# A decoder layer's linear attention: numerator and denominator computed transposed, with the key-value sums as the stationary operand

## The chip, the cores and the metric

One Trainium2 chip, one of its cores. The metric is the device time of one execution in microseconds. The kernel before took 568.69 us, the median of three runs (567.56 to 572.29).

## The reference, cut to what matters

A post-norm decoder layer on 32 tiles (sequences) of 128 tokens by 256 channels: linear attention on x, softmax attention on a context, a ternary gated FFN, a layer norm after each. The change lies in the first part. Per tile, with H = 16 heads of d = 16 channels and m = 64 random features:

```python
proj = einsum('bhld,md->bhlm', x, orf) / d_k ** 0.25          # x is q or k, split into heads
norm = sum(x * x, axis=-1, keepdims=True) / (2.0 * sqrt(d_k))
phi  = (exp(proj - norm) + EPS) / sqrt(m)                      # EPS = 1e-6
kv   = einsum('bhlm,bhld->bhmd', k_phi, v)
ksum = sum(k_phi, axis=2)
num  = einsum('bhlm,bhmd->bhld', q_phi, kv)
den  = einsum('bhlm,bhm->bhl', q_phi, ksum)
out  = (num / den[..., None])                                  # heads joined, then @ Wo.T + bo
```

## The kernel before, in words

A tile t of 128 tokens sits on the 128 partitions and passes through some hundred named steps. The kernel is a software pipeline written out by hand. Each engine has a function `iteration(i, par)` that lists its steps with a lag: `go(step, i, par, lag)` runs the step for tile i - lag. Iteration i of every engine goes through the same 32 tiles at lags 0 to 10, so some ten tiles are in flight. An engine takes its list strictly in the order written; a step first waits for its producers (`wait(eng, name, t, off)` waits until step `name` has been done for tile t + off) and at its end raises its own semaphore in `done`. A step that waits holds up all that stands behind it on its engine. Iterations 0 to 13 are unrolled, then a loop takes two at a time, and ten more unrolled iterations drain the pipeline: 42 in all.

The steps that the change and the prediction touch:

- Query features. `phq0`, `phq1` (TensorE, lag 3) make the features' exponents with features on the partitions and tokens along the free dimension; `ephq0`, `ephq1` (ScalarE, lag 3, L578 to L584) apply exp and write `phq`, 8 pairs of heads x 128 tokens, that is 128 x 1024 in float32.
- Key-value sums. `kvs` (TensorE) and `vsm`, `kve` (VectorE) make kvT, `kvp` (TensorE, lag 3, L1137) transposes it into a PSUM bank, and `kvm_` (VectorE, lag 3, L816) copies it to `kvm` through a block mask, with 17 columns for each head: 16 values and the key sum.
- `nump` (TensorE, lag 3, the last step of an iteration, L1146) has one matmul that adds epsilon times the column sums and 8 matmuls, one for each pair of heads, with phq[:, k] stationary and 34 columns of kvm moving. Tokens come out on the partitions. A float32 matmul shows in the trace as two instructions.
- `rd` and `at` (VectorE, lag 4, L825 and L830) take the reciprocal of the 16 denominators of a token and multiply. `aTp` (TensorE, L1155) transposes the result in two halves, `aT` (ScalarE, L594) copies it to `attT`, `wo` (TensorE, L1163) projects it.
- First layer norm, lag 5: `y1` (VectorE) makes the statistics, `rs1` (GpSimd, four small instructions, L436) the factors, `x1_` (ScalarE, L558) applies them. `x1_` also waits for `ya2` of lag 7 (GpSimd, L418), because x1 has two buffers. Then `x1Tp` (TensorE), `x1T_` (ScalarE), `tm` (TensorE), `thi` (ScalarE), `tlo` (VectorE).
- Between `x1Tp` and `tm` TensorE's list holds `mTp`, `u1`, `dn` and `vm`. After `thi` ScalarE's list holds `ot_`, `x2_`, `p0`, `p1`, `xT_`. `x2_` releases `am` on VectorE, and after `am` VectorE has only short steps until the next iteration, which begins with `nlo`, `rd`, then `y3`, `sd`, `sg`, `y1`, `at`, `m0`.
- Softmax maxima and FFN gate: `m0` (VectorE, lag 6, two reductions, L869) reads the bank that `g0` (TensorE, lag 8) overwrites, so `g0` waits for `m0`; `th0` (ScalarE, L640) waits for `g0`, and `ephq0` stands right behind `th0` in ScalarE's list. `th1` stands behind `x1_`; `gl1` on VectorE waits for it.
- GpSimd's list: xqf (8), lo (2), hq1 (9), hq0 (9), rs1 (5), ya2 (7), rs3 (10), rs2 (7), xhi, xlo (0), xb (4), chi (4), nf (1), clo (4), each with its lag.

Eight PSUM banks are shared by all of it, and six DMA transposes and copies per tile go through SyncE's queue.

Of the kernel before, what the change touches and what calls it, by code (L numbers as in the profile page):

```python
# [12 lines left out]
P = 128  # L13
# [17 lines left out]
def decoder_kernel(nc: bass.Bass, x, ctx_in, Wq, bq, Wk, bk, Wv, bv, Wo, bo, orf,  # L31
# [4 lines left out]
    with ExitStack() as stack:  # L36
# [6 lines left out]
        def sem(name):  # L43
# [9 lines left out]
        kvmask = sb("kvmask", [P, PAIRS, 2, DV])  # L53
        epsc = sb("epsc", [P, P])
# [132 lines left out]
        at_num = pb[4][:, 0:H * DV]  # L187
# [5 lines left out]
        at_aT = pb[6][:, 0:256]  # L193
# [48 lines left out]
        def wait_ahead(eng, t, *producers):  # L242

            counts = [t + off + 1 for _, off in producers]
            counts = [v if isinstance(v, int) else eng.to_reg(v) for v in counts]
            eng.wait_ge(ids, 3)
            for (name, _), v in zip(producers, counts):
                if not isinstance(v, int) or v > 0:
                    eng.wait_ge(done[name], v)  # L250
# [104 lines left out]
        def _(pool):  # L355
# [5 lines left out]
            g.memset(kvmask[:, :, :, :], 1.0).then_inc(zeroed, 1)  # L361
# [4 lines left out]
            g.memset(epsc[:, :], PHI_EPS).then_inc(zeroed, 1)  # L366
# [8 lines left out]
            pool.wait_ge(zeroed, 18)  # L375
            for m in (idf, idh, idb):
                g.affine_select(out=m[:, :], in_=m[:, :], **eye).then_inc(ids, 1)
            g.memset(ctxv[:, :, :, DK:DV], 1.0).then_inc(masks, 1)
            g.memset(vv[:, :, :, DK:DV], 1.0).then_inc(masks, 1)
            g.affine_select(out=mask8[:, :], in_=mask8[:, :], compare_op=ALU.is_ge, fill=0.0, base=0,  # L380
                            pattern=[[-DK, 8]], channel_multiplier=1).then_inc(masks, 1)
            g.affine_select(out=kvmask[:, :, :, :], in_=kvmask[:, :, :, :], compare_op=ALU.is_ge, fill=0.0, base=0,
                            pattern=[[0, PAIRS], [-64, 2], [0, DV]], channel_multiplier=1).then_inc(masks, 1)

            g.memset(pkC[:, :, 2, 0:1], 1.0).then_inc(masks, 1)
            pool.wait_ge(masks, 5)
            g.affine_select(out=mask8[:, :], in_=mask8[:, :], compare_op=ALU.is_ge, fill=0.0, base=DK - 1,
                            pattern=[[DK, 8]], channel_multiplier=-1).then_inc(masks, 1)
            g.affine_select(out=kvmask[:, :, :, :], in_=kvmask[:, :, :, :], compare_op=ALU.is_ge, fill=0.0, base=63,
                            pattern=[[0, PAIRS], [64, 2], [0, DV]], channel_multiplier=-1).then_inc(masks, 1)  # L390
            pool.wait_ge(masks, 7)
            pool.wait_ge(b_in, 64)

            def xhi(t, par):

                landed(pool, x_in, t, par)
                wait(pool, "xTp", t, -1)
                g.tensor_tensor(xpk[:, 0, :], xs[:, par, :], onesf[:, 0:1].to_broadcast([P, D]),
                                ALU.mult).then_inc(done["xhi"], 1)
# [49 lines left out]
            def chi(t, par):  # L449

                landed(pool, c_in, t, par)
                wait_moved(pool, "cT", t, par, -1)
                c3 = cs[:, par, :].rearrange("p (h d) -> p h d", h=H)
                g.tensor_tensor(pkC[:, :, 0:2, :], c3.unsqueeze(2).to_broadcast([P, H, 2, DK]),
                                onesf[:, 0:1].unsqueeze(2).unsqueeze(3).to_broadcast([P, H, 2, DK]),
                                ALU.mult).then_inc(done["chi"], 1)
# [6 lines left out]
            def xqf(t, par):  # L463

                wait(pool, "qnt", t)
                g.tensor_tensor(xq[:, par, :], xm[:, par, :], nmagic[:, :].to_broadcast([P, D]),  # L466
                                ALU.add).then_inc(done["xqf"], 1)

            def hq0(t, par):
                wait(pool, "hm0", t)  # L470
                g.tensor_tensor(hq[:, 0, :], hm[:, 0, :], nmagic[:, :].to_broadcast([P, 512]),
                                ALU.add).then_inc(done["hq0"], 1)

            def hq1(t, par):
                wait(pool, "hm1", t)
                g.tensor_tensor(hq[:, 1, :], hm[:, 1, :], nmagic[:, :].to_broadcast([P, 512]),  # L476
                                ALU.add).then_inc(done["hq1"], 1)

            def iteration(i, par):
# [3 lines left out]
                go(hq0, i, par, 9)  # L483
                go(rs1, i, par, 5)
# [13 lines left out]
        def _(act):  # L498
# [95 lines left out]
            def aT(t, par):  # L594
                wait(act, "aTp", t)
                copy(attT[:, :, :], at_aT.rearrange("p (c t) -> p c t", c=2), "aT")
# [61 lines left out]
            def iteration(i, par):  # L658
# [12 lines left out]
                go(aT, i, par, 4)  # L671
# [4 lines left out]
                go(thi, i, par, 5)  # L676
                go(ot_, i, par, 10)
# [8 lines left out]
        def _(dve):  # L686
# [7 lines left out]
            dve.wait_ge(masks, 7)  # L694
# [121 lines left out]
            def kvm_(t, par):  # L816

                wait(dve, "kvp", t)
                v.tensor_tensor(kvm[:, :, :, :],
                                at_kv.rearrange("p (c e) -> p c e", e=32)[:, :, 0:DV].unsqueeze(2).to_broadcast(  # L820
                                    [P, PAIRS, 2, DV]), kvmask[:, :, :, :], ALU.mult).then_inc(done["kvm"], 1)

            heads = at_num.rearrange("p (h d) -> p h d", h=H)

            def rd(t, par):  # L825

                wait(dve, "nump", t)
# [526 lines left out]
```

## Time and profile before

| | |
|---|---|
| median of 3 runs | 568.69 us (567.56 to 572.29) |
| the profiled execution's own time | 565.91 us |
| its span, first to last instruction | 564.2 us |
| TensorE matmul busy | 486.1 us (86%) |
| VectorE busy | 472.4 us (84%) |
| ScalarE busy | 411.2 us (73%) |
| GpSimd busy | 387.6 us (69%) |
| mean granted TensorE clock | 0.943 |
| chain that ended last, by engine | TensorE 60%, VectorE 12%, DMA 9%, ScalarE 7% |

How to read it. In the trace PE is TensorE's matmuls (PEld its weight loads), DVE is VectorE, ACT ScalarE, POOL GpSimd, SP SyncE. L1151 is line 1151 of the kernel. A line names the instruction of a step: L828 is `rd`, L865 and L866 are the two reductions of `m0` or `m1`, L576 is any of the feature exponentials, L555 any normalisation on ScalarE, L511 any ScalarE copy. Matmuls overlap and their ends are modelled, so a busy TensorE is not TensorE at its peak. Instructions of one engine overlap slightly too: the start of one to the start of the next is some 0.05 to 0.12 us less than a duration.

### The profile page before, as it was taken

To read this page: it belongs to the slowest core of one execution; us is meant where nothing else is said; L and a number is where in the kernel's file an instruction comes from. 1 tells how busy PE (TensorE), PEld (TensorE's weight loads), DVE (VectorE), ACT (ScalarE), POOL (GpSimd) and SP (SyncE) were. 2 spreads that over 40 slices of the span, in tenths; PEclk is the share of its full clock that TensorE was granted. 3 is DMA by queue.
4 is the path that set the end of the run, shared out by engine and by line. 5 is a ranking of instruction groups with operands and counts; after the bars stand their busy time and mean duration, and the time that the engine had idled before them with its cause. 6 is when DMAs were issued, how large, how long until landed. Compare 5 with 4: busy or idle time off the path is not lost.

```text
span 564.2 us, 17426 instructions
## 1 busy us (share of the span) xinstructions
PE 486.1 (86%) x5932; PEld 345.5 (61%) x5990; DVE 472.4 (84%) x1380; ACT 411.2 (73%) x811; POOL 387.6 (69%) x768
## 2 busy tenths in 40 slices
PE   3056999999999998999999999999999998977651
PEld 2034766677667676777777777777777776654320
DVE  0784565889999998999999999999999998998671
ACT  0226667778888887888888888888888887867531
POOL 7032665677777777788777777788788876665432
PEclk9576999999999999999999999999999999998765
DMA  5604776566877775556565656566555587473111
GB/s 142 221 0 82 138 133 110 87 122 122 135 131 133 132 125 110 125 124 131 117 130 120 130 118 130 119 129 124 121 125 123 124 124 122 87 113 67 41 45 37
DMA packets 192649, 64.14 MB, mean 114 GB/s; under 512 B 172384, under 2 KB 192352, under 8 KB 192608
## 3 DMA queue, kind: packets, MB, share of 16 engines
q1 hardware_dynamic: 190080, 60.46, 55.3%
q10 hardware_dynamic: 2528, 3.15, 1.7%
q8 instruction: 24, 0.39, 0.3%
q14 instruction: 17, 0.14, 0.1%
HBM read 17.31 MB, written 4.19 MB: 38 GB/s over the span
## 4 chain that ended last, share of the span: by engine, by line
PE 60%; DVE 12%; DMA 9%; ACT 7%; issue 4%; SPq 4%; POOL 4%; ACTq 0%; POOLq 0%; DVEq 0%
PE bank L1084 9%; PE bank L1151 8%; PE bank L1274 5%; DMA hqT<-hq 5%; PE bank L1244 5%; PE bank L1297 4%; PE bank L1167 3%; PE bank L1104 3%; PE bank L1149 3%; PE bank L1133 2%; PE bank L1099 2%; PE bank L1181 2%; PE bank L1261 2%; DMA tT<-nmT 2%; PE bank L1224 1%
## 5 line engine op out<-in xcount | busy, mean ns | idle before, releaser
L1084 PE MATMUL bank<-wq_hi,xT 128*128 128x512 f16 (+1 forms) x256 | 71.7, 336 | 0.9 <-ACT xT L511 0.7
L1151 PEld LDWEIGHTS bank<-kvm,phq 128*128 128x128 f32 x512 | 62.2, 192 | 2.5
L1151 PE MATMUL bank<-kvm,phq 128*128 128x34 f32 x512 | 59.8, 272 | 0.0
L416 POOL TENSOR_TENSOR pkA<-qk,pkA 128x512 f16<-128x512 f32 x32 | 37.6, 1176 | 31.7 <-ACT pkA L511 31.6
L466 POOL TENSOR_TENSOR xq<-xm,nmagic 128x256 bf16<-128x256 f32 x32 | 19.6, 613 | 51.5 <-DVE xm L911 51.5
L430 POOL TENSOR_TENSOR rs<-ve,mhalf 128x1 f32<-128x1 f32 x96 | 52.9, 552 | 0.0
L865 DVE TENSOR_REDUCE negm<-bank 128x4 f16<-128x512 f32 x64 | 43.8, 685 | 8.6 <-PE bank L1200 8.5
L555 ACT ACTIVATE x<-y,nmr,rs 128x256 f32<-128x256 f32 x64 | 38.3, 599 | 11.1 <-DVE y L976 9.7
L915 DVE SCALAR_TENSOR_TENSOR g<-th,bank 128x512 f32<-128x512 f32 x64 | 43.2, 676 | 3.7 <-ACT th L643 3.6
L1244 PE MATMUL bank<-pT,ctxv 128*32 128x128 f32 x1024 | 42.4, 284 | 4.5 <-ACT pT L620 4.3
L511 ACT ACTIVATE pkT<-bank 128x512 f16<-128x512 f32 x32 | 19.1, 597 | 37.0 <-PE bank L1181 37.0
L1297 PE MATMUL bank<-downT,hqT 128*128 128x256 bf16 x256 | 34.6, 280 | 12.8 <-DMA hqT<-hq 12.8
L866 DVE TENSOR_REDUCE negm<-bank 128x4 f16<-128x512 f32 x64 | 43.5, 680 | 0.0
L922 DVE TENSOR_REDUCE hmax<-hh 128x1 f32<-128x512 f32 x64 | 43.2, 676 | 0.0
L1084 PE MATMUL bank<-wq_lo,xT 128*128 128x256 f16 (+1 forms) x128 | 42.8, 334 | 0.0
L576 ACT ACTIVATE phq<-bank 128x512 f32<-128x512 f32 x64 | 38.0, 593 | 5.7 <-PE bank L1099 5.7
L576 ACT ACTIVATE phk<-bank 128x512 f32<-128x512 f32 x64 | 39.4, 622 | 3.2 <-PE bank L1104 3.2
L919 DVE TENSOR_TENSOR hh<-g,bank 128x512 f32<-128x512 f32 x64 | 40.9, 679 | 0.0
L619 ACT ACTIVATE pT<-bank 128x512 f32<-128x512 f32 x64 | 37.6, 588 | 4.1 <-PE bank L1225 4.1
L1297 PEld LDWEIGHTS bank<-downT,hqT 128*128 128x128 bf16 x256 | 24.2, 100 | 26.4 <-DMA hqT<-hq 18.2
L476 POOL TENSOR_TENSOR hq<-hm,nmagic 128x512 bf16<-128x512 f32 x32 | 33.3, 1042 | 8.4 <-ACT hm L655 8.4
L837 DVE BATCH_NORM_STATS2 st<-y 128x6 f32<-128x256 f32 x96 | 38.7, 403 | 0.0
(180 smaller groups left out, 1611.5 us busy)
## 6 DMA issues: line engine op xcount, KB each, us to landing
xs<-in_x_dram SPq DMA_DIRECT2D x32, 128.0 KB, 2.5
xr<-in_x_dram SPq DMA_DIRECT2D x32, 128.0 KB, 2.2
cs<-in_ctx_dram SPq DMA_DIRECT2D x32, 128.0 KB, 2.2
out_dram<-ot SPq DMA_DIRECT2D x32, 128.0 KB, 1.9
ffn_ld<-in_L_ffn_w_gate_dram ACTq DMA_DIRECT2D x1, 1024.0 KB, 5.5
ffn_ld<-in_L_ffn_w_up_dram ACTq DMA_DIRECT2D x1, 1024.0 KB, 8.7
ffn_ld<-in_L_ffn_w_down_dram ACTq DMA_DIRECT2D x1, 1024.0 KB, 10.5
pkAT<-pkA SPq DMA_TRANSPOSE x64, 3.2
```

The source lines that it names most:

```text
L430: g.tensor_tensor(rs[n - 1][:, :], ve[n - 1][:, :], mhalf[:, :], ALU.pow).then_inc(done[f"pw{n}"], 1)
L576: sc.activation(o, i.rearrange("p (c t) -> p c t", c=parts), ACT.Exp, scale=0.5).then_inc(done[name], 1)
L837: v.bn_stats(st[n - 1][:, :], y[n - 1][:, par, :]).then_inc(done[f"stats{n}"], 1)
L865: v.tensor_reduce(negm[:, 0, cols], even.rearrange("p (c t) -> p c t", c=4), AX, ALU.max, negate=True)
L866: v.tensor_reduce(negm[:, 1, cols], odd.rearrange("p (c t) -> p c t", c=4), AX, ALU.max, negate=True).then_inc(done[name], 1)
L915: v.scalar_tensor_tensor(g1[:, n, :], th[:, n, :], 1.0, gate, ALU.add, ALU.mult).then_inc(done[f"gl{n}"], 1)
L919: v.tensor_tensor(hh[:, n, :], g1[:, n, :], up, ALU.mult).then_inc(done[f"hu{n}"], 1)
L922: v.tensor_reduce(hmax2[:, n:n + 1], hh[:, n, :], AX, ALU.max, apply_absolute_value=True).then_inc(done[f"hh{n}"], 1)
L1084: last = T.matmul(o, xT[:, 2 * part + c, :], w[:, c, cols], start=(n == 0), stop=(n == 5))
L1151: last = T.matmul(at_num[:, 2 * DV * k:2 * DV * (k + 1)], phq[:, par, k, :], kvm[:, k, :, :].rearrange("p h d -> p (h d)"), start=False, s ...
L1244: last = T.matmul(at_pv[32 * j:32 * j + 32, q * P:(q + 1) * P], ctxv[:, par, h, :], pT[:, grp, odd, k, :], start=True, stop=True)
L1297: last = T.matmul(at_dn, hqT[:, k, :], downT[:, k, :], start=(k == 0), stop=(k == 7))
```

## The change

TensorE's operands are swapped. `kvm` now holds for each pair of heads a 128 x 32 stationary block for the values and a second one for the denominators (the ones column of `vv` is widened to 16 columns, so the key sum comes 16 times), and 16 matmuls move the 128 tokens of phq[:, k] past them. Four pairs fill the four column groups of 32. The result has channels on the partitions and tokens along the free dimension: 256 columns of numerators and 256 of denominators, one full bank. `rd` takes the reciprocal of 128 x 256 elements, `at` multiplies and writes `attT` directly; `aTp` and `aT` are gone, and `wo` waits for `at`. `kvm_` moves from VectorE's list to ScalarE's, as two copies of 64 partitions; the off-diagonal blocks stay zero from the setup. Epsilon is added to `phq` itself by a new step `phe` (GpSimd, lag 3, 128 x 1024 in float32, in place), placed between `hq0` and `rs1`; `nump` waits for it too. Five GpSimd steps (`xhi`, `chi`, `xqf`, `hq0`, `hq1`) turn from `tensor_tensor` with a broadcast constant into `tensor_scalar` with immediates. `dn` waits for `ephq1` of the tile six later where it waited for `aT`.

```diff
...
-        kvm = sb("kvm", [P, PAIRS, 2, DV])
-        rden = sb("rden", [P, H])
-        att = sb("att", [P, H, DK])
+        kvm = sb("kvm", [P, 2, PAIRS, 2, DK])
+        rden = sb("rden", [P, 2, P])
...
-        at_num = pb[4][:, 0:H * DV]
+        at_num = pb[4][:, :]
...
-        def wait_ahead(eng, t, *producers):
+        def wait_ahead(eng, t, *producers, queues=()):
 
 
             counts = [t + off + 1 for _, off in producers]
             counts = [v if isinstance(v, int) else eng.to_reg(v) for v in counts]
+            bytes_in = [v if isinstance(v, int) else eng.to_reg(v) for _, v in queues]
             eng.wait_ge(ids, 3)
+            for (semaphore, _), v in zip(queues, bytes_in):
+                if not isinstance(v, int) or v > 0:
+                    eng.wait_ge(semaphore, v)
             for (name, _), v in zip(producers, counts):
                 if not isinstance(v, int) or v > 0:
                     eng.wait_ge(done[name], v)
...
-            g.memset(kvmask[:, :, :, :], 1.0).then_inc(zeroed, 1)
+            g.memset(kvm[:, :, :, :, :], 0.0).then_inc(zeroed, 1)
...
-            g.memset(vv[:, :, :, DK:DV], 1.0).then_inc(masks, 1)
+            g.memset(vv[:, :, :, DK:32], 1.0).then_inc(masks, 1)
...
             def xhi(t, par):
 
-                landed(pool, x_in, t, par)
-                wait(pool, "xTp", t, -1)
-                g.tensor_tensor(xpk[:, 0, :], xs[:, par, :], onesf[:, 0:1].to_broadcast([P, D]),
-                                ALU.mult).then_inc(done["xhi"], 1)
+                wait_ahead(pool, t, ("xTp", -1), queues=((x_in[par], t * 8 - par * 8 + 16),))
+                g.tensor_scalar(xpk[:, 0, :], xs[:, par, :], 1.0, 0.0, ALU.mult, ALU.add).then_inc(done["xhi"], 1)
...
+            def phe(t, par):
+                wait_ahead(pool, t, ("ephq1", 0), ("ephq0", 0))
+                g.tensor_scalar(phq[:, par, :, :], phq[:, par, :, :], PHI_EPS, 1.0, ALU.add, ALU.mult).then_inc(
+                    done["phe"], 1)
...
             def chi(t, par):
 
-                landed(pool, c_in, t, par)
-                wait_moved(pool, "cT", t, par, -1)
+                before = (par - 1) % 2
+                wait_ahead(pool, t, queues=((c_in[par], t * 8 - par * 8 + 16),
+                                            (moved["cT"][before], (t - 1 - before) * 8 + 16)))
                 c3 = cs[:, par, :].rearrange("p (h d) -> p h d", h=H)
-                g.tensor_tensor(pkC[:, :, 0:2, :], c3.unsqueeze(2).to_broadcast([P, H, 2, DK]),
-                                onesf[:, 0:1].unsqueeze(2).unsqueeze(3).to_broadcast([P, H, 2, DK]),
-                                ALU.mult).then_inc(done["chi"], 1)
+                g.tensor_scalar(pkC[:, :, 0:2, :], c3.unsqueeze(2).to_broadcast([P, H, 2, DK]), 1.0, 0.0,
+                                ALU.mult, ALU.add).then_inc(done["chi"], 1)
...
-                wait(pool, "qnt", t)
-                g.tensor_tensor(xq[:, par, :], xm[:, par, :], nmagic[:, :].to_broadcast([P, D]),
-                                ALU.add).then_inc(done["xqf"], 1)
+                wait_ahead(pool, t, ("qnt", 0))
+                g.tensor_scalar(xq[:, par, :], xm[:, par, :], 1.0, -MAGIC, ALU.mult, ALU.add).then_inc(done["xqf"], 1)
 
             def hq0(t, par):
-                wait(pool, "hm0", t)
-                g.tensor_tensor(hq[:, 0, :], hm[:, 0, :], nmagic[:, :].to_broadcast([P, 512]),
-                                ALU.add).then_inc(done["hq0"], 1)
+                wait_ahead(pool, t, ("hm0", 0))
+                g.tensor_scalar(hq[:, 0, :], hm[:, 0, :], 1.0, -MAGIC, ALU.mult, ALU.add).then_inc(done["hq0"], 1)
 
             def hq1(t, par):
-                wait(pool, "hm1", t)
-                g.tensor_tensor(hq[:, 1, :], hm[:, 1, :], nmagic[:, :].to_broadcast([P, 512]),
-                                ALU.add).then_inc(done["hq1"], 1)
+                wait_ahead(pool, t, ("hm1", 0))
+                g.tensor_scalar(hq[:, 1, :], hm[:, 1, :], 1.0, -MAGIC, ALU.mult, ALU.add).then_inc(done["hq1"], 1)
 
             def iteration(i, par):
                 go(xqf, i, par, 8)
                 go(lo, i, par, 2)
                 go(hq1, i, par, 9)
                 go(hq0, i, par, 9)
+                go(phe, i, par, 3)
                 go(rs1, i, par, 5)
                 go(ya2, i, par, 7)
...
-            def aT(t, par):
-                wait(act, "aTp", t)
-                copy(attT[:, :, :], at_aT.rearrange("p (c t) -> p c t", c=2), "aT")
+            def kvm_(t, par):
+
+                wait(act, "kvp", t)
+                for e in range(2):
+                    half = slice(64 * e, 64 * e + 64)
+                    last = sc.activation(kvm[half, :, :, e, :],
+                                         at_kv[half, :].rearrange("p (c n d) -> p n c d", n=2, d=DK), ACT.Copy)
+                last.then_inc(done["kvm"], 1)
...
-                go(aT, i, par, 4)
                 go(vh, i, par, 6)
                 go(x1T_, i, par, 5)
                 go(mT, i, par, 6)
                 go(sq, i, par, 1)
                 go(thi, i, par, 5)
+                go(kvm_, i, par, 3)
                 go(ot_, i, par, 10)
...
-            def kvm_(t, par):
-
-                wait(dve, "kvp", t)
-                v.tensor_tensor(kvm[:, :, :, :],
-                                at_kv.rearrange("p (c e) -> p c e", e=32)[:, :, 0:DV].unsqueeze(2).to_broadcast(
-                                    [P, PAIRS, 2, DV]), kvmask[:, :, :, :], ALU.mult).then_inc(done["kvm"], 1)
-
-            heads = at_num.rearrange("p (h d) -> p h d", h=H)
-
             def rd(t, par):
 
                 wait(dve, "nump", t)
-                v.reciprocal(rden[:, :], heads[:, :, DK]).then_inc(done["rd"], 1)
+                v.reciprocal(rden[:, :, :], at_num[:, 2 * P:].rearrange("p (g t) -> p g t", g=2)).then_inc(done["rd"], 1)
 
             def at(t, par):
                 wait(dve, "rd", t)
-                v.tensor_tensor(att[:, :, :], heads[:, :, 0:DK],
-                                rden[:, :].unsqueeze(2).to_broadcast([P, H, DK]), ALU.mult).then_inc(done["at"], 1)
+                v.tensor_tensor(attT[:, :, :], at_num[:, 0:2 * P].rearrange("p (g t) -> p g t", g=2), rden[:, :, :],
+                                ALU.mult).then_inc(done["at"], 1)
...
                 go(v_, i, par, 1)
-                go(kvm_, i, par, 3)
                 go(ad3, i, par, 9)
...
             def nump(t, par):
 
                 wait(pe, "kvm", t)
-                T.matmul(at_num, epsc[:, :], kvm[:, :, :, :].rearrange("p c h d -> p (c h d)"), start=True, stop=False)
-                for k in range(PAIRS):
-                    last = T.matmul(at_num[:, 2 * DV * k:2 * DV * (k + 1)], phq[:, par, k, :],
-                                    kvm[:, k, :, :].rearrange("p h d -> p (h d)"), start=False, stop=(k == PAIRS - 1))
+                wait(pe, "phe", t)
+                for n in range(2):
+                    for k in range(PAIRS):
+                        j, at0 = k % 4, 2 * P * n + P * (k // 4)
+                        last = T.matmul(at_num[32 * j:32 * j + 32, at0:at0 + P],
+                                        kvm[:, n, k, :, :].rearrange("p e d -> p (e d)"), phq[:, par, k, :],
+                                        start=True, stop=True)
                 last.then_inc(done["nump"], 1)
 
-            def aTp(t, par):
+            def wo(t, par):
                 wait(pe, "at", t)
-                wait(pe, "ephq1", t, 1)
-                av = att[:, :, :].rearrange("p h d -> p (h d)")
-                for k in range(2):
-                    last = T.transpose(at_aT[:, k * P:(k + 1) * P], av[:, k * P:(k + 1) * P], idf[:, :])
-                last.then_inc(done["aTp"], 1)
-
-            def wo(t, par):
-                wait(pe, "aT", t)
                 wait(pe, "gl1", t, -4)
...
-                wait(pe, "aT", t, 5)
+                wait(pe, "ephq1", t, 6)
...
                 go(kvs, i, par, 3)
-                go(aTp, i, par, 4)
                 go(g1_, i, par, 8)
```

## Rows read from the trace of the kernel before

**Rows 1.** Instruction groups (line, engine, operation, shapes, count | busy us, mean ns | idle before): TensorE.
```profile
L1151 PE MATMUL bank<-kvm,phq 128*128 128x34 f32 x512 | 59.8, 272 | 0.0
...
L1244 PE MATMUL bank<-pT,ctxv 128*32 128x128 f32 x1024 | 42.4, 284 | 4.5 <-ACT pT L620 4.3 <-PE bank L1244 0.2
...
L1149 PE MATMUL bank<-kvm,epsc 128*128 128x272 f32 x64 | 23.1, 443 | 0.3 <-DVE kvm L819 0.3
...
L1160 PE MATMUL bank<-idf,att 128*128 128x128 f32 x64 | 13.9, 300 | 0.0
```

**Rows 2.** Stretches, in the order of the header: busy us (count) of each engine, clock, DMA.
```profile
300.00:350.00 50.00, 49.31 (x610) 36.27 (x615) 47.99 (x145) 42.36 (x88) 40.46 (x79) 1.00 0.56 116
```

**Rows 3.** Timeline of VectorE (start us, duration us): `rd` of tiles 4 and 31.
```profile
100.13 0.26 DVE L828 RECIPROCAL rden<-bank 128x16 f32<-128x16 f32 x1 [0.25 <-PE bank L1151]
...
494.96 0.26 DVE L828 RECIPROCAL rden<-bank 128x16 f32<-128x16 f32 x1 [0.60 <-PE bank L1151]
```

**Rows 4.** Instruction groups: VectorE, the reciprocals and the masked copy.
```profile
L819 DVE TENSOR_TENSOR kvm<-bank,kvmask 128x272 f32<-128x272 f32 x32 | 13.8, 432 | 3.0 <-PE bank L1142 3.0
...
L828 DVE RECIPROCAL rden<-bank 128x16 f32<-128x16 f32 x32 | 8.2, 255 | 9.7 <-PE bank L1151 9.7
...
L902 DVE RECIPROCAL arec<-acl 128x1 f32<-128x1 f32 x32 | 5.0, 155 | 0.0
```

**Rows 5.** Instruction groups: GpSimd's arithmetic and memset, and the ScalarE copy that goes.
```profile
L471 POOL TENSOR_TENSOR hq<-hm,nmagic 128x512 bf16<-128x512 f32 x32 | 33.3, 1042 | 0.8 <-ACT hm L650 0.8
...
L511 ACT ACTIVATE attT<-bank 128x256 f32<-128x256 f32 x32 | 12.0, 376 | 0.4 <-PE bank L1160 0.4
...
L364 POOL MEMSET ctxv<- 128x1024 f32 x1 | 1.0, 952 | 0.0
```

**Rows 6.** Timeline of VectorE in one steady iteration: `rd`, end of `m0`, `am`, next `rd`.
```profile
278.38 0.25 DVE L828 RECIPROCAL rden<-bank 128x16 f32<-128x16 f32 x1
...
281.05 0.68 DVE L866 TENSOR_REDUCE negm<-bank 128x4 f16<-128x512 f32 x1
...
290.63 0.41 DVE L892 TENSOR_REDUCE amax<-x 128x1 f32<-128x256 f32 x1
...
292.65 0.26 DVE L828 RECIPROCAL rden<-bank 128x16 f32<-128x16 f32 x1 [0.17 <-PE bank L1151]
```

**Rows 7.** Timeline of ScalarE in that iteration: `hi`, `th0`, `ephq0`, `thi`, `ot_`.
```profile
277.81 1.08 ACT L511 ACTIVATE pkA<-qk 128x1024 f16<-128x1024 f32 x1
...
283.26 0.69 ACT L643 ACTIVATE th<-bank,sgate 128x512 f32<-128x512 f32 x1 [0.44 <-PE bank L1274]
283.85 0.59 ACT L576 ACTIVATE phq<-bank 128x512 f32<-128x512 f32 x1
...
288.22 0.60 ACT L511 ACTIVATE pkT<-bank 128x512 f16<-128x512 f32 x1 [1.12 <-PE bank L1181]
288.71 0.59 ACT L555 ACTIVATE ot<-y,nmr,rs 128x256 f32<-128x256 f32 x1
```

**Rows 8.** Timeline of GpSimd in that iteration: `lo`, first of `rs1`, `ya2`.
```profile
278.97 1.17 POOL L416 TENSOR_TENSOR pkA<-qk,pkA 128x512 f16<-128x512 f32 x1 [0.58 <-ACT pkA L511]
...
282.07 0.20 POOL L425 TENSOR_TENSOR ve<-mv,lneps 128x1 f32<-128x1 f32 x1
...
283.23 0.74 POOL L420 TENSOR_TENSOR y<-ox,x 128x256 f32<-128x256 f32 x1
```

**Rows 9.** Timeline of TensorE in that iteration: `x1Tp`.
```profile
285.34 0.38 PE L1174 MATMUL bank<-idf,x 128*128 128x128 f32 x2
```

**Rows 10.** Chain of waits near the end (start us, us, what): `m0` to `th0`.
```profile
484.75 0.61 DVE negm L866
485.37 0.35 issue
485.72 0.39 PE bank L1274
486.13 0.69 ACT th L643
```

**Rows 11.** Stretches near the end, columns as in rows 2.
```profile
490.00:507.00 17.00, 12.79 (x154) 9.42 (x157) 15.85 (x50) 11.55 (x24) 10.79 (x23) 1.00 0.60 84
507.00:511.00 4.00, 3.84 (x54) 2.39 (x52) 2.73 (x10) 3.01 (x6) 3.10 (x6) 0.57 0.53 113
```

More of the change, by code:

```diff
@@ L52, in decoder_kernel @@
         maskhi = sb("maskhi", [P, 2])
-        kvmask = sb("kvmask", [P, PAIRS, 2, DV])
-        epsc = sb("epsc", [P, P])
         onesf = sb("onesf", [P, P])
@@ L192, in decoder_kernel @@
         at_phq1 = pb[6][:, :]
-        at_aT = pb[6][:, 0:256]
         at_dn = pb[6][:, 0:256]
@@ L365, in _ @@
             g.memset(negm[:, :, :], 0.0).then_inc(zeroed, 1)
-            g.memset(epsc[:, :], PHI_EPS).then_inc(zeroed, 1)
             g.memset(onesf[:, :], 1.0).then_inc(zeroed, 1)
@@ L374, in _ @@
             g.memset(vv[:, :, :, :], 0.0).then_inc(zeroed, 1)
-            pool.wait_ge(zeroed, 18)
+            pool.wait_ge(zeroed, 17)
             for m in (idf, idh, idb):
@@ L378, in _ @@
             g.memset(ctxv[:, :, :, DK:DV], 1.0).then_inc(masks, 1)
-            g.memset(vv[:, :, :, DK:DV], 1.0).then_inc(masks, 1)
+            g.memset(vv[:, :, :, DK:32], 1.0).then_inc(masks, 1)
             g.affine_select(out=mask8[:, :], in_=mask8[:, :], compare_op=ALU.is_ge, fill=0.0, base=0,
                             pattern=[[-DK, 8]], channel_multiplier=1).then_inc(masks, 1)
-            g.affine_select(out=kvmask[:, :, :, :], in_=kvmask[:, :, :, :], compare_op=ALU.is_ge, fill=0.0, base=0,
-                            pattern=[[0, PAIRS], [-64, 2], [0, DV]], channel_multiplier=1).then_inc(masks, 1)
             g.memset(pkC[:, :, 2, 0:1], 1.0).then_inc(masks, 1)
-            pool.wait_ge(masks, 5)
+            pool.wait_ge(masks, 4)
             g.affine_select(out=mask8[:, :], in_=mask8[:, :], compare_op=ALU.is_ge, fill=0.0, base=DK - 1,
                             pattern=[[DK, 8]], channel_multiplier=-1).then_inc(masks, 1)
-            g.affine_select(out=kvmask[:, :, :, :], in_=kvmask[:, :, :, :], compare_op=ALU.is_ge, fill=0.0, base=63,
-                            pattern=[[0, PAIRS], [64, 2], [0, DV]], channel_multiplier=-1).then_inc(masks, 1)
-            pool.wait_ge(masks, 7)
+            pool.wait_ge(masks, 5)
             pool.wait_ge(b_in, 64)
             def xhi(t, par):
-                landed(pool, x_in, t, par)
-                wait(pool, "xTp", t, -1)
-                g.tensor_tensor(xpk[:, 0, :], xs[:, par, :], onesf[:, 0:1].to_broadcast([P, D]),
-                                ALU.mult).then_inc(done["xhi"], 1)
+                wait_ahead(pool, t, ("xTp", -1), queues=((x_in[par], t * 8 - par * 8 + 16),))
+                g.tensor_scalar(xpk[:, 0, :], xs[:, par, :], 1.0, 0.0, ALU.mult, ALU.add).then_inc(done["xhi"], 1)
             def xlo(t, par):
@@ L693, in _ @@
             v.tensor_copy(xwv_rep[:, :, :], xw_ld[:, 2, :].unsqueeze(1).to_broadcast([DK, 8, DK])).then_inc(rep, 1)
-            dve.wait_ge(masks, 7)
+            dve.wait_ge(masks, 5)
             v.tensor_reduce(mask2[:, :], mask8[:, :].rearrange("p (s h) -> p h s", h=2), AX, ALU.add).then_inc(prep, 1)
@@ L1038, in _ @@
             pe.wait_ge(rep, 6)
-            pe.wait_ge(masks, 7)
+            pe.wait_ge(masks, 5)
             def ffn_means():
```

2 rows, old and new, of the table done are left out of this document.

## The prediction

> **What bounds the kernel now.** I read the busy time by stretch first. In 50 us of the steady part TensorE is busy for 49.31 and VectorE for 47.99, ScalarE and GpSimd for 42.36 and 40.46 [rows 2]: two engines are full, TensorE by a nose. Then the pace. `rd` of tile 4 starts at 100.13 and of tile 31 at 494.96 [rows 3], 394.83 us for 27 iterations, 14.62 us each (14.27 in the one iteration of [rows 6], as the looped iterations alternate). The groups of instructions say what the change may take from each engine, and the timelines of one iteration [rows 6 to 9] what waits for what. The last view decides here: engines work through lists in a fixed order, and a step put into a list with a late producer holds all that stands behind it.
>
> **TensorE.** Out go the pair matmuls (59.8 us), the epsilon matmul (23.1) and the two transposes (13.9) [rows 1]: 96.8 us, 3.02 a tile. In come 16 float32 matmuls a tile with 32 stationary and 128 moving columns. The kernel has exactly this form in its attention-weighted sums, 16 a tile, for 42.4 us [rows 1], 1.32 a tile. TensorE saves 1.7 us a tile. That form's mean is 284 ns for 1024 instructions, so its low sum rests on the four column groups working side by side; if the new ones didn't, they could cost several us a tile, but operands and column order are alike. That would be the change not doing what it says: in the loop below TensorE would be late with `nump`, for more than the 1.7 us; I give it nothing of its own.
>
> **VectorE.** `kvm_` leaves: 0.43 us. `at` keeps its 256 elements. `rd` grows from 16 to 256 elements per partition. The trace has reciprocals of one element at 155 ns and of 16 at 255 [rows 4]: 100 ns for 15 elements, 6.7 ns each, so 255 + 240 x 6.67 = 1855 ns. The low end takes the 100 ns for something else (the short one reads SBUF, the long one PSUM) and prices `rd` like the 272-element copy, 0.43 us. The high end lets the slope be a quarter steeper, 8.3 ns or 2.25 us, since the two rows differ in memory and stride; how much that hides is my estimate. I take 1.86, because the slope is that of the same instruction; VectorE gains 1.60 and loses 0.43, net +1.17 us a tile. The trace shows more than one cycle an element, but by its slope fewer than eight.
>
> **ScalarE.** `aT` leaves with 0.38 us, two half-partition copies of the same 256 elements come, 0.38 each [rows 5], less the overlap of 0.11 seen between successive copies (288.22 to 288.71 for 0.60 [rows 7]): 0.54 us. By load that is nothing, 42.36 of 50. By place it is not: they stand between `thi` and `ot_`, so `ot_`, `x2_`, `p0`, `p1` and `xT_` come 0.54 later.
>
> **GpSimd.** `phe` handles 1024 elements. Between what ends? Below, the memset of 1024 float32 elements, 0.95 us; above, twice the 512-element `tensor_tensor` of 1.04, 2.08 us [rows 5]. It reads one operand, so I take 1.0, near the memset. The five steps turned to `tensor_scalar` save, by the same ends, between nothing and half of their time; GpSimd had slack, and what is saved before `phe` is spent waiting for it. Only in the last iterations, where `xqf`, `hq1` and `hq0` stand alone in the chain, may 1 or 2 us come back.
>
> **Where phe waits.** It stands before `rs1`, `ya2`, `rs3` and `rs2`, and needs `ephq0` of the same iteration. Now `rs1` starts at 282.07 [rows 8]; `ephq0` starts at 283.85 and takes 0.59 [rows 7], until 284.44. So all four come later, and with `rs1` and `ya2` late `x1_` is, and behind `x1_` in their lists `th1`, `x1T_` and the copies on ScalarE, and on TensorE all from `x1Tp` on (`u1`, `dn`, `vm`, `tm`, `wo`, `nump`). The late work ends in `rd` and `m0` of the next iteration, and `m0` releases `g0`, `th0` and, behind it, `ephq0`. That closes a loop which must be walked once per iteration. Its length, from `rd` to the next `rd`:
> - `rd` to the start of `m0`'s second reduction, 281.05 - 278.38 = 2.67 [rows 6], plus 1.60 for the reciprocal: 4.27.
> - From there to `th0`, 486.13 - 484.75 = 1.38 [rows 10]; `th0` to `ephq0` 0.59, `ephq0` 0.59 [rows 7]: 2.56.
> - Hand-off to GpSimd 0.08 (`hi` ends at 277.81 + 1.08, `lo` starts at 278.97 [rows 7, 8]) and `phe` 1.00: 1.08.
> - `rs1` and `ya2`, 282.07 to 283.97 [rows 8]: 1.90.
> - Hand-off 0.08 and `x1_` 0.60 (of a normalisation's 0.59 [rows 7]), hand-off 0.05: 0.73.
> - `x1Tp` to `thi` through `mTp`, `u1`, `dn`, `vm`, `tm`, 288.22 - 285.34 [rows 7, 9]: 2.88.
> - `thi` to `ot_` 0.49 [rows 7], `kvm_` 0.54, `ot_` to `x2_` 0.49, `x2_` 0.60, hand-off 0.05: 2.17.
> - `am` to the next `rd`, 2.02 less the wait of 0.17 [rows 6]: 1.85.
>
> Sum 17.44 us against 14.62, +2.82. VectorE by load would need only 14.62 less its idle share of 4% (0.59), plus 1.17: 15.20. So the loop leads, and TensorE's saving falls off the critical path. The loop holds while tiles stand at its lags, `rd` of tile 4 to that of tile 31: 27 x 2.82 = 76 us. Iterations before have no gate yet, and GpSimd's late `rs1` may add 2 or 3; the last give back about as much. The profiled execution took 565.9 us, 2.8 under the median of the runs; 568.7 + 76 is 645, and I take 643, since some hand-offs overlap. The other moved items: `kvm_` leaves VectorE's list ahead of `ad3`, which gets earlier; `dn`'s new wait is for something done earlier in its iteration; the setup's masks go where weights are still loading. I cost all three at nothing; without cover each is under 0.5 us an iteration.
>
> **Rivals.**
> 1. VectorE alone is the bound: `ephq0` comes early enough, because TensorE has 1.7 us to spare, that `phe` doesn't hold `rs1`. Then (15.20 - 14.62) x 27 = 16, with some waits 20: 588. For it: VectorE is the fullest engine after the change. Against: `ephq0` stands behind `th0`, which waits for VectorE's `m0`, not for TensorE's load.
> 2. Faster: the reciprocal costs about its old 0.25 plus 0.15, and GpSimd's wait costs nothing. VectorE would need 14.03 + 0.15 - 0.43 = 13.75, with waits 14.0, TensorE less: 27 x 0.6 = 16 us, 552. It decides at a reciprocal under about 0.8 us and, above all, at a loop shorter than 14.6, which asks 2.8 us out of the sum.
> 3. The loop stands and the reciprocal is cheap (0.43): 17.44 - 1.43 = 16.0, 606 to 615 as other paths close in; I say 612. The other way, with `rd` at its high end of 2.25 us, 17.83 and 654.
> 4. TensorE's clock falls. With 13 us of work in 17.4 it is busy for 75%. A stretch like that exists: 12.79 of 17.00 us at a granted clock of 1.00, but the next 4 us show 0.57, on the way between its levels of 2.4 and 1.2 GHz, after a lull [rows 11]. If half of the iterations ran their 2.9 us of transposes and matmuls in the loop at half speed, 27 x 1.45 = 39: 682.
>
> **How the numbers follow.** Chances: my loop with `rd` and `phe` near my prices 0.66, the same with the reciprocal at its high end 0.10, with a cheap one 0.04, VectorE alone 0.07, clock 0.06, faster 0.04, no change (0.03; gains and waits cancel). The own ends of the loop are 16.0 and 17.44 + 1.08 (`phe` at 2.08) + 0.4. The range leaves out the last cases on either side: 610 to 670. Slower by over 1% (about what can be told from no change) 0.93, within 1% 0.03, faster 0.04.
>
> **What would show it.** `phe`'s group: about 1000 ns, and ScalarE's phq as what ended GpSimd's idle time before it, 2 to 4 us an iteration. `rden` near 1850 ns. Steady iterations of 17.4 us. TensorE idle by some 2 us before the transposes of x1, waiting for ScalarE's x1; TensorE and VectorE both busy for 80 to 90%. If GpSimd never idles before `phe`, or the pace is 15.2, the loop was wrong.

## The result, and the profile after

The changed kernel takes 679.8 us, the median of four runs (678.4 to 681.6), against 569.4 for the kernel before: ratio 1.194, 95% interval 1.188 to 1.200. I forecast 643 and a range up to 670. The direction and the main mechanism (a loop across the engines) were right. The size was not, 110 us more instead of 74, because one mechanism, a lower TensorE clock, stood outside my sum.

The page of the kernel after, its heads and the groups that answer to [rows 1, 4, 5]; columns as there.
```profile
span 676.7 us, 18420 instructions
...
PE 484.3 (72%) x6374; PEld 310.3 (46%) x6374; DVE 508.5 (75%) x1348; ACT 422.9 (63%) x843; POOL 367.8 (54%) x797
...
ACT 29%; PE 26%; DVE 17%; POOL 13%; issue 10%; DMA 3%; SPq 1%; ACTq 1%; POOLq 0%; DVEq 0%
...
L551 ACT ACTIVATE x<-y,nmr,rs 128x256 f32<-128x256 f32 x64 | 38.0, 594 | 103.1 <-POOL y L418 91.4
...
L409 POOL TENSOR_SCALAR phq<-phq 128x1024 f32<-128x1024 f32 x32 | 33.4, 1044 | 91.2 <-ACT phq L572 91.2
...
L1160 PE MATMUL bank<-idf,x 128*128 128x128 f32 x64 | 14.8, 316 | 82.2 <-ACT x L551 82.1
...
L820 DVE RECIPROCAL rden<-bank 128x256 f32<-128x256 f32 x32 | 56.0, 1751 | 0.8 <-PE bank L1144 0.8
...
L1144 PE MATMUL bank<-phq,kvm 128*32 128x128 f32 x1024 | 34.6, 276 | 0.0
...
L472 POOL TENSOR_SCALAR hq<-hm 128x512 bf16<-128x512 f32 x32 | 19.8, 619 | 10.2 <-ACT hm L656 10.2
```
No engine is full any more: TensorE falls from 86% to 72% of the span, VectorE from 84% to 75%. What grew is idle time with three names in a row: GpSimd waits 91 us for phq (the queries' exponentials) before the epsilon step, ScalarE waits 91 us for `ya2` before x1, TensorE waits 82 us for x1. The chain of waits, three fifths TensorE before, is now spread over four engines, as it would be if a loop across them set the pace. TensorE's new `nump` costs 1.08 us a tile (34.6 / 32), the reciprocal 1.75.

One steady iteration on ScalarE, the answer to [rows 7], from `kvm_` of one iteration to x1 of the next:
```profile
343.24 0.60 ACT L507 ACTIVATE pkT<-bank 128x512 f16<-128x512 f32 x1 [2.85 <-PE bank L1167]
343.73 0.76 ACT L595 ACTIVATE kvm<-bank 64x256 f32<-64x256 f32 x2
344.51 0.60 ACT L551 ACTIVATE ot<-y,nmr,rs 128x256 f32<-128x256 f32 x1
...
352.96 0.69 ACT L644 ACTIVATE th<-bank,sgate 128x512 f32<-128x512 f32 x1 [0.40 <-PE bank L1260]
353.55 0.59 ACT L572 ACTIVATE phq<-bank 128x512 f32<-128x512 f32 x1
357.37 0.60 ACT L551 ACTIVATE x<-y,nmr,rs 128x256 f32<-128x256 f32 x1 [3.23 <-POOL y L418]
```
Between the second exponential's end (354.14) and x1 (357.37) ScalarE stands still for 3.23 us. That is GpSimd's turn:
```profile
354.31 1.04 POOL L409 TENSOR_SCALAR phq<-phq 128x1024 f32<-128x1024 f32 x1 [2.72 <-ACT phq L572]
355.44 0.19 POOL L423 TENSOR_TENSOR ve<-mv,lneps 128x1 f32<-128x1 f32 x1
...
356.55 0.72 POOL L418 TENSOR_TENSOR y<-ox,x 128x256 f32<-128x256 f32 x1
```
The pace, with `rd` of tile 0, tile 4 and tile 31 and two in a row in the middle, as in [rows 3, 6]:
```profile
59.57 1.75 DVE L820 RECIPROCAL rden<-bank 128x256 f32<-128x256 f32 x1
...
108.69 1.76 DVE L820 RECIPROCAL rden<-bank 128x256 f32<-128x256 f32 x1 [0.19 <-PE bank L1144]
...
347.34 1.75 DVE L820 RECIPROCAL rden<-bank 128x256 f32<-128x256 f32 x1
...
608.01 1.75 DVE L820 RECIPROCAL rden<-bank 128x256 f32<-128x256 f32 x1
```
(608.01 - 108.69) / 27 = 18.49 us an iteration against 14.62 [rows 3], where I had 17.44. The one that starts at 347.34 takes 17.9 us (the next is at 365.28). Many of its neighbours take 19.6, and the stretches of the iteration before it say why (TensorE's busy time, the granted clock after the fifth engine):
```profile
336.00:340.00 4.00, 1.37 (x7) 0.82 (x8) 1.74 (x5) 2.02 (x6) 3.52 (x13) 0.88 0.06 12
340.00:344.00 4.00, 4.00 (x24) 3.08 (x22) 2.62 (x6) 1.15 (x3) 3.79 (x7) 0.69 0.01 1
...
340.00:342.00 2.00, 2.00 (x11) 1.42 (x10) 1.66 (x3) 0.38 (x1) 1.90 (x5) 0.50 0.01 2
...
344.00:348.00 4.00, 3.13 (x74) 2.10 (x72) 3.64 (x15) 3.94 (x9) 0.41 (x1) 1.00 0.46 125
...
356.00:360.00 4.00, 1.98 (x17) 1.61 (x18) 2.34 (x6) 2.41 (x6) 3.49 (x12) 1.00 0.00 0
```
After a lull TensorE goes part of the way at a granted clock of 0.50 (340 to 342 us), its lower level of 1.2 GHz, just where its matmuls lie on the path. The same work, x1Tp to the copy thi, took 4.61 us there (338.63 to 343.24) and 2.94 in the next iteration (358.02 to 360.96):
```profile
338.63 0.44 PE L1160 MATMUL bank<-idf,x 128*128 128x128 f32 x2 [2.65 <-ACT x L551]
...
339.69 1.92 PE L1283 MATMUL bank<-downT,hqT 128*128 128x256 bf16 x8
...
358.02 0.44 PE L1160 MATMUL bank<-idf,x 128*128 128x128 f32 x2 [2.60 <-ACT x L551]
...
358.78 1.04 PE L1283 MATMUL bank<-downT,hqT 128*128 128x256 bf16 x8
```
Both iterations have a lull of the same length (2.65 and 2.60 us), and only one is slow. What picks it no run here shows.

### The profile page after: what moved, and what is told of

The parts are those of the page before. It is cut to its first block, busy times and chain, and to the rows that moved or that the text cites. A ratio compares the mean times of both kernels' runs of the same rounds, so it can differ in the third digit from the quotient of the medians.

```text
span 676.7 us, 18420 instructions
## 1 busy us (share of the span) xinstructions
PE 484.3 (72%) x6374; PEld 310.3 (46%) x6374; DVE 508.5 (75%) x1348; ACT 422.9 (63%) x843; POOL 367.8 (54%) x797
## 4 chain that ended last, share of the span: by engine, by line
ACT 29%; PE 26%; DVE 17%; POOL 13%; issue 10%; DMA 3%; SPq 1%; ACTq 1%; POOLq 0%; DVEq 0%
PE bank L1075 5%; PE bank L1283 5%; PE bank L1260 5%; POOL phq L409 5%; ACT x L551 4%; POOL y L418 3%; ACT pT L621 3%; ACT kvm L595 3%; ACT phq L572 2%; ACT th L644 2%; POOL rs L428 2%; ACT ot L551 2%; PE bank L1167 2%; PE bank L1160 2%; ACT pkA L507 2%
## 5 line engine op out<-in xcount | busy, mean ns | idle before, releaser
L409 POOL TENSOR_SCALAR phq<-phq 128x1024 f32<-128x1024 f32 x32 | 33.4, 1044 | 91.2 <-ACT phq L572 91.2
L1075 PE MATMUL bank<-wq_hi,xT 128*128 128x512 f16 (+1 forms) x256 | 79.6, 364 | 0.7 <-ACT xT L507 0.7
L1160 PE MATMUL bank<-idf,x 128*128 128x128 f32 x64 | 14.8, 316 | 82.2 <-ACT x L551 82.1
L464 POOL TENSOR_SCALAR xq<-xm 128x256 bf16<-128x256 f32 x32 | 13.3, 417 | 88.9 <-DVE xm L903 88.9
L820 DVE RECIPROCAL rden<-bank 128x256 f32<-128x256 f32 x32 | 56.0, 1751 | 0.8 <-PE bank L1144 0.8
L1160 PEld LDWEIGHTS bank<-idf,x 128*128 128x128 f32 x64 | 6.8, 146 | 96.6 <-ACT x L551 96.6
L1283 PE MATMUL bank<-downT,hqT 128*128 128x256 bf16 x256 | 44.1, 330 | 8.0 <-DMA hqT<-hq 8.0
L1075 PE MATMUL bank<-wq_lo,xT 128*128 128x256 f16 (+1 forms) x128 | 46.6, 364 | 0.0
L1260 PE MATMUL bank<-gateT,xqT 128*128 128x512 bf16 x128 | 39.6, 400 | 5.7 <-DVE negm L858 5.1
L1260 PE MATMUL bank<-upT,xqT 128*128 128x512 bf16 x128 | 41.2, 407 | 1.2 <-DVE negm L858 1.0
```

What stands on the lines that cost most here:

```text
L409: g.tensor_scalar(phq[:, par, :, :], phq[:, par, :, :], PHI_EPS, 1.0, ALU.add, ALU.mult).then_inc(done["phe"], 1)
L820: v.reciprocal(rden[:, :, :], at_num[:, 2 * P:].rearrange("p (g t) -> p g t", g=2)).then_inc(done["rd"], 1)
L1075: last = T.matmul(o, xT[:, 2 * part + c, :], w[:, c, cols], start=(n == 0), stop=(n == 5))
L1260: last = T.matmul(o, xqT[:, k, :], w[:, k, 512 * n:512 * n + 512], start=(k == 0), stop=(k == 1))
L1283: last = T.matmul(at_dn, hqT[:, k, :], downT[:, k, :], start=(k == 0), stop=(k == 7))
```

## The experiments

All ratios are to the kernel before on the same chip. "Pace" is `rd` of tile 4 to `rd` of tile 31 over 27, from the trace.

**1. Is it the place of the epsilon step?** a_phe_late:
```diff
-                go(phe, i, par, 3)
                 go(rs1, i, par, 5)
                 go(ya2, i, par, 7)
                 go(rs3, i, par, 10)
                 go(rs2, i, par, 7)
+                go(phe, i, par, 3)
```

> The changed kernel with the epsilon step moved in GpSimd's list from before rs1 to after rs2; nothing else differs. Theory 1 (the loop: ephq0, epsilon step, rs1, ya2, x1 and back through rd and m0 sets the pace): the loop is cut, VectorE's load is the next bound, some 15.2 us an iteration against 14.6 before, TensorE has no long lull and keeps its full clock, total 585 to 595 us. Theory 2 (the time is the new form's own, the long reciprocal and the copies on ScalarE, and the place of the epsilon step counts little): 650 us or more.

587.9 us, ratio 1.035 (1.032 to 1.038), pace 15.34. One line moved gives back 92 of the 110 us, the clock's share among them. A stretch of its steady part, the answer to [rows 2]:
```profile
300.00:350.00 50.00, 42.60 (x656) 28.46 (x660) 47.38 (x136) 41.96 (x87) 36.99 (x78) 1.00 0.52 116
```
VectorE is the full engine (47.38 of 50), TensorE has room (42.60 against 49.31), the clock is whole. The time and the pace are those of my rival 1, priced at 588 and 15.20. That the place of the step closes a loop is shown.

**2. Is it the clock?** a_warm gives TensorE work in the lull ahead of x1Tp:
```diff
                 wait(pe, "m1", t, 2)
+                for _ in range(4):
+                    for k in range(2):
+                        T.matmul(at_u0, xqT[:, k, :], upT[:, k, 0:512], start=(k == 0), stop=(k == 1))
                 inner(at_u0, upT, 0, "u0")
```

> The changed kernel with u0's two matmuls issued five times instead of once, 1.7 us of repeated work in the 2.6 us in which TensorE waits for x1. Theory 1 (half of the iterations take 19.6 instead of 17.9 us because the granted clock falls to half in one stretch of 3.4 us after that lull): the steady iterations all take about 17.9 us at full clock, total 655 to 662. Theory 2 (the alternation comes from the loop of two iterations or from queues, the clock is a bystander): 680 or above.

665.9 us, ratio 1.172 (1.169 to 1.176): more matmuls, 14 us less. In the middle every iteration takes 17.9 us, pace 17.71.
```profile
300.00:350.00 50.00, 41.91 (x583) 25.69 (x587) 41.26 (x117) 36.13 (x74) 30.25 (x64) 1.00 0.50 110
```
Between tile 4 and tile 31 the clock costs (18.49 - 17.71) x 27 = 21 us. The repeats fill the lull and add work at once, so the run does not tell which of the two holds the clock up. Busy time by itself does not tell the cases apart: TensorE is busy for 85% of run 1's stretch and 84% of this one, both at 1.00, and for 84% of one in b_phe (run 5) at 0.88, where the low clock itself makes its matmuls longer. The total shows less and missed my 655 to 662, because the repeats lie on the chain while the pipeline drains: from the last `rd` to the end it takes 77.1 us with them, 68.7 without.

**3. Is the long reciprocal on the path?** a_rd16 leaves out the reciprocal of 240 of the 256 denominators in a partition:
```diff
-                v.reciprocal(rden[:, :, :], at_num[:, 2 * P:].rearrange("p (g t) -> p g t", g=2))
+                v.reciprocal(rden[:, :, 0:8], at_num[:, 2 * P:].rearrange("p (g t) -> p g t", g=2)[:, :, 0:8])
```

> The changed kernel with the reciprocal taken of 16 of the 256 denominators in a partition; the other 240 are left at one, so this part of the division is left out. Theory 1 (rd lies in the loop): every iteration is shorter by the 1.5 us of the reciprocal, total 625 to 640 us. Theory 2 (VectorE waits anyway, the reciprocal fills its slack): within 5 us of 680.

683.4 us, ratio 1.206 (1.200 to 1.211): nothing gained. My theory missed by 43 us or more, and the rival's number came out. Its reason, slack on VectorE, did not: with the long reciprocal VectorE's `m0` ends only 0.15 us before the `g0` that waits for it (below). The trace has two causes. ScalarE in this kernel:
```profile
310.37 0.60 ACT L508 ACTIVATE pkT<-bank 128x512 f16<-128x512 f32 x1 [2.53 <-PE bank L1168]
...
320.06 0.69 ACT L645 ACTIVATE th<-bank,sgate 128x512 f32<-128x512 f32 x1 [0.37 <-PE bank L1261]
320.64 0.59 ACT L573 ACTIVATE phq<-bank 128x512 f32<-128x512 f32 x1
324.47 0.60 ACT L552 ACTIVATE x<-y,nmr,rs 128x256 f32<-128x256 f32 x1 [3.24 <-POOL y L419]
```
From thi to x1 it takes 14.10 us, with the long reciprocal 14.13 (343.24 to 357.37). In both, ScalarE's own list from thi to the second exponential is full but for 0.4 us, the wait of `th0` for `g0`. What `g0` waits for tells the two kernels apart. `m0`'s second reduction, ScalarE's copy oxT, the transposes `oxp` that read it and `g0`, first with the long reciprocal:
```profile
350.68 0.63 ACT L507 ACTIVATE oxT<-bank 128x512 f32<-128x512 f32 x1
...
351.50 0.68 DVE L858 TENSOR_REDUCE negm<-bank 128x4 f16<-128x512 f32 x1
...
352.33 0.59 PE L1260 MATMUL bank<-gateT,xqT 128*128 128x512 bf16 x2
```
then with the short one:
```profile
317.40 0.68 DVE L859 TENSOR_REDUCE negm<-bank 128x4 f16<-128x512 f32 x1
...
317.81 0.63 ACT L508 ACTIVATE oxT<-bank 128x512 f32<-128x512 f32 x1
...
318.49 0.66 PE L1248 MATMUL bank<-idf,oxT 128*128 128x128 f32 x4 [0.23 <-ACT oxT L508]
...
319.64 0.38 PE L1261 MATMUL bank<-gateT,xqT 128*128 128x512 bf16 x1 [0.16 <-issue]
```
Counted from thi, `m0` ends 8.94 us later with the long reciprocal and 7.71 with the short one, but oxT starts 7.44 later in both, and `g0` 9.09 and 9.27. So a second strand, ScalarE's list as far as oxT and from there TensorE's, reaches `g0` at the same time as VectorE's. And the clock fell more often: 100 us of the steady part show 0.93 here, two stretches of 50 us show 0.97 with the long reciprocal.

**4. The same question at full clock.** a_warm_rd16 has the edits of 2 and 3; a_warm_rd16_kvmdve besides puts `kvm_`'s two copies back in VectorE's list behind `v_`.

> The changed kernel with both: u0's matmuls issued five times (full clock) and the reciprocal taken of 16 of 256 denominators in a partition (so most of the division is left out). Theory 1 (two paths close the loop: VectorE's with the reciprocal, 17.9 us an iteration, and ScalarE's own list from thi to ephq0, which is full but for 0.4 us, 17.5): the shorter reciprocal gives back only 0.4 us an iteration, total 652 to 660 against 666 with the full reciprocal. Theory 2 (VectorE's path alone closes the loop, and the shorter reciprocal was hidden in the earlier run by the lower clock): 1.5 us an iteration, 620 to 630.

654.4 us, ratio 1.153 (1.149 to 1.157); steady iterations alternate between 17.5 and 17.9. As theory 1 said: 1.5 us off VectorE's path give 0.4 or less an iteration, 11.5 us in all (pace 17.48 against 17.71).

> The kernel of the run above with kvm's two half-partition copies back in VectorE's list, behind v_; ScalarE's list is 0.78 us shorter between thi and ephq0 (most of the division is left out as there). Theory 1 (ScalarE's list closes the loop there): 17.5 less 0.78, 16.7 us an iteration, unless TensorE's list closes in at about 17; total 630 to 645. Theory 2 (ScalarE isn't on the path): the same as the run above.

655.2 us, ratio 1.156 (1.152 to 1.160), pace 17.47: no gain, theory 1 missed by 10 us or more. ScalarE's list became shorter, but now waits within it:
```profile
315.19 0.60 ACT L552 ACTIVATE x<-y,nmr,rs 128x256 f32<-128x256 f32 x1 [0.72 <-DVE y L968]
```
This is `x2_` waiting for `ad3`, in front of which the copies now stand on VectorE. The 0.7 us was moved from one strand of the loop to another. It does not show that ScalarE was off the path; that it was on it rests on the times of run 3.

**5. The loop without the new form.** b_phe is the kernel before, with only the epsilon step at its place and `nump` waiting for it; b_phe_warm adds the repeated u0.
```diff
                 go(hq0, i, par, 9)
+                go(phe, i, par, 3)
                 go(rs1, i, par, 5)
...
                 wait(pe, "kvm", t)
+                wait(pe, "phe", t)
```

> The kernel before, with nothing but the epsilon step added at its place before rs1, and nump waiting for it (epsilon is then added twice, the epsilon matmul stays). Theory 1: the loop alone, here through TensorE's old nump of 2.4 us, is about 16.8 us an iteration, total 625 to 645 us. Theory 2 (the epsilon step is 1.0 us on an engine with slack): within 5 us of the kernel before, 569.

721.6 us, the median of four executions from 706.6 to 728.2 (mean granted clock 0.87 in the shortest, 0.84 to 0.86 in the others). The ratio on record, 1.274 (1.267 to 1.281), is that of the three longer ones; the shortest, whose trace is read here, has 706.6 / 567.75 = 1.245. By either it is slower than the whole change, and theory 1 (625 to 645) missed by over 60 us. On TensorE, where the clock is whole, x1's transposes come 17.80 us apart, 12.30 of them without a real lull up to g0:
```profile
215.45 0.44 PE L1181 MATMUL bank<-idf,x 128*128 128x128 f32 x2 [2.83 <-ACT x L561]
...
227.75 0.38 PE L1281 MATMUL bank<-gateT,xqT 128*128 128x512 bf16 x1 [0.16 <-issue]
...
233.25 0.44 PE L1181 MATMUL bank<-idf,x 128*128 128x128 f32 x2 [2.83 <-ACT x L561]
```
So here TensorE's list, with its old `nump`, is a third strand of that length. In the second half of this run iterations take 20.5 us.

> The kernel before with the epsilon step at its place before rs1, and u0's matmuls issued five times in the lull before x1Tp. Theory 1 (the loop at full clock is 17.7 us an iteration here, closed by TensorE's list from x1Tp through the old nump to g0; what lies above that in the run without the repeats, 20.4 us in its second half, is the clock): pace 17.7 throughout, total 655 to 668. Theory 2 (the slow second half has another cause): 700 or more.

667.6 us, ratio 1.175 (1.172 to 1.178), pace 17.69, clock 1.00 in the steady part: the repeats gave back 39 us of b_phe's shortest execution (706.6) and 54 of its median. What the transposed form is worth inside the loop is hence next to nothing at full clock (665.9 us and ratio 1.172 against 667.6 and 1.175); its merit there is a less frequent fall of the clock.

**6. The new form with the loop cut and the reciprocal short.** a_late_rd16 has the edits of 1 and 3.

> The changed kernel with the epsilon step behind rs2 and the reciprocal taken of 16 of 256 denominators in a partition (most of the division is left out). Theory 1 (with the loop cut, VectorE's load is the bound and the reciprocal of 1.75 us is what makes it so): 588 less up to 1.5 us an iteration, 548 to 562 us, faster than the kernel before. Theory 2 (something else keeps the new form slow, such as copies on ScalarE or TensorE's order): 575 or more.

561.7 us, ratio 0.989 (0.986 to 0.993). In the loop the short reciprocal gave nothing as built and 11.5 us at full clock, here it gives 26: the same instruction, priced by what is the bound. It is the largest part of what makes the new form, with its step behind `rs2`, slower than the old form with the same step (587.9 against 556.7 in run 7). The other 5 us are still there without it, so TensorE's shorter `nump` does not show in the time here either.

**7. What of the change is worth keeping?** b_late_noeps keeps the old form and takes the five `tensor_scalar` edits and the epsilon step, behind `rs2`, in place of the epsilon matmul. b_ts has the five edits alone. b_late_kvmact adds to b_late_noeps `kvm`'s copy on ScalarE behind `x2_`.
```diff
                 wait(pe, "kvm", t)
-                T.matmul(at_num, epsc[:, :], kvm[:, :, :, :].rearrange("p c h d -> p (c h d)"), start=True, stop=False)
+                wait(pe, "phe", t)
...
                 go(rs2, i, par, 7)
+                go(phe, i, par, 3)
                 go(xhi, i, par, 0)
```

> The kernel before, in its old form (features stationary, small reciprocal), with three parts of the change that cost nothing on a full engine: the five tensor_scalar forms on GpSimd, and the epsilon step, put behind rs2, in place of the epsilon matmul. Theory 1 (TensorE's list is the bound and each of its matmuls counts): 0.66 us an iteration less on TensorE, VectorE close behind: 552 to 562 us. Theory 2 (VectorE is as full, so TensorE's saving shows little): 564 to 569.

556.7 us, ratio 0.981 (0.978 to 0.984), pace 14.39 against 14.62: of the 0.66 us of theory 1 the steady part shows 0.23.

> The kernel before with the five GpSimd steps as tensor_scalar and nothing else. Theory 1 (TensorE's list bounds the steady part, so the gain of the version with the late epsilon step came from the epsilon matmul that it leaves out): 564 to 568, one or two us from the last iterations. Theory 2 (shorter GpSimd steps are where that gain came from): 554 to 560.

563.6 us, ratio 0.993 (0.991 to 0.996), a little below theory 1's range, with the pace unchanged at 14.61.

> The version with old form, late epsilon step and no epsilon matmul (556.7 us), and besides kvm's copy on ScalarE, as two half-partition copies behind x2, instead of VectorE's masked one. Theory 1 (VectorE is as full as TensorE there, its 0.35 us an iteration counts in part): 548 to 555. Theory 2 (TensorE alone is the bound, and the softmax exponentials behind the copies come 0.78 us later): 556 to 565.

561.9 us, ratio 0.991 (0.988 to 0.995), theory 2's number. Where the 5 us arise is not shown: the profiled executions of the two versions are alike (559.8 and 560.0 us, pace 14.39 and 14.38). The best version is b_late_noeps, 1.9% faster than the kernel before (1.6 to 2.2), with the epsilon matmul gone and a granted clock of 1.00 between 200 and 400 us.

## Why the prediction was wrong, by its steps

- **The loop** was right in kind: it took the place of TensorE's load, at full clock it costs (17.71 - 14.62) x 27 = 83 us, predicted 76. From rd to rd in the clean iterations 17.9 against my 17.44: `kvm_` took 0.78, not 0.54, the hand-offs about `phe` 0.17 and 0.09 where I had one of 0.08; the reciprocal was 0.10 cheaper. `phe` at 1.04 and the copies' place were as said.
- **The clock**, my rival 4, is the step that failed. My sum priced all of TensorE's work in the loop at full clock and put the clock at nothing. I gave it 0.06 as an alternative to the loop and cited a stretch with TensorE 75% busy at full clock [rows 11]. But it is no alternative: the loop makes the lull of 2.6 us ahead of x1, and the lull is what goes before the slow stretches. It had to stand in the same sum. Measured: the granted clock is 0.97 over the steady stretches, every second iteration is 1.6 us longer, 21 us of the profiled run. Without these 21 us the time would be some 659 (an estimate, 680 less 21), inside my range. Rival 4's own number, 682, came close to 680 by luck: it had 39 us for the clock, nearly twice the measured, and nothing for the filling or for a longer loop.
- **The filling of the pipeline** I put at 2 or 3 us. From `rd` of tile 0 to that of tile 4 it took 49.1 us against 41.3 (first `rd` of the kernel before at 58.86), 8 more. ScalarE already stands still for 3.25 us before x1 in iteration 7, behind the epsilon step and before `g0` gates anything. With the step behind `rs2` the filling takes 44.8, so its place makes 4.3 of the 8 us; what makes the rest was not tested.
- These three make 83 + 21 + 8 = 112, the difference of the spans (676.7 - 564.2). Against my terms the loop is 7 us more, the clock 21 and the filling 8, nearly all of the 37 between 643 and 680.
- **Rival 3**, a cheap reciprocal in the loop, 612: refuted (683, and 654 at full clock). I had walked one path round the loop and took it for the only one. ScalarE's list and, in the old form, TensorE's were within half a microsecond of it.
The trace has 1.04 for the whole instruction and fits it: 1044, 619 and 417 ns for 1024, 512 and 256 elements are 0.83 and 0.79 ns for each further element, with some 0.2 us that do not grow.
- **TensorE** saved 3.02 - 1.08 = 1.94 us a tile, 0.2 more than said, and it was worth nothing here: off the path.
- **VectorE alone**, rival 1 with 15.20 and 588 us, is what run 1 gave (pace 15.34, 587.9 us), where the step doesn't hold `rs1`. As built it does.

## What to carry to other kernels

A step put into an in-order list costs its wait for all that stands behind it: compare when its producer ends with when the next step in the list now starts, and if the late work feeds that producer an iteration later, add up the loop. Where several strands of the loop are of one length, shortening one gives nothing; look at the fullest engine's list on each before pricing an edit. And where a change makes TensorE wait for two or three microseconds in each iteration, read the granted clock stretch by stretch and put it in the same sum as the wait: here it was 21 us, and 39 or more in b_phe.

## What the runs showed of the hardware

TensorE did the same eight matmuls in 1.04 us and, after a lull of 2.65 us, in 1.92 us, in neighbouring iterations. With lulls of 2.8 us in each iteration the mean granted clock of b_phe was 0.88 between 300 and 400 us, with TensorE busy for 84% of it; with 1.7 us of repeated matmuls in each lull (b_phe_warm) it was 1.00. Sixteen float32 matmuls of 128 x 32 stationary by 128 moving, 276 ns each instruction, took 1.08 us together in four column groups. On GpSimd a 512-element `tensor_scalar` with immediates takes 619 ns where `tensor_tensor` with a broadcast operand took 1042, and one of 256 elements 417 against 613.
